# fp32 products for the output projection and the second expert layer's down projection, with new orders

**Profiler page.** The page is one execution under the profiler, slowest core; times in us unless marked ns, Lnnn a source line. Parts: engine busy times, 40 slices in busy tenths (PEclk is TensorE's granted clock), DMA queues, the critical chain, the costliest instruction groups (busy, mean ns, idle before and its releaser), DMA issues.

```text
span 179.4 us, 4074 instructions; the slowest of 8 cores (178.6 to 179.4 us)
## 1 busy us (share of the span) xinstructions
PE 166.2 (93%) x1306; PEld 141.8 (79%) x1306; DVE 157.6 (88%) x492; ACT 118.0 (66%) x314; POOL 103.3 (58%) x137
## 2 busy tenths in 40 slices
PE   7789999999999999998999999999799898899980
PEld 6558868787798787797899999999557377889970
DVE  1389999989999999889669898999999969789995
ACT  2248999879958999993643464586123029999830
POOL 1227978987799756973436404760740724754761
PEclk9999999999999999999999999999999999999998
DMA  4896403034343001200000000000000000000002
GB/s 98 163 337 234 136 4 132 7 130 126 120 152 103 34 0 25 112 0 0 4 0 0 5 0 0 2 4 0 0 0 4 2 0 0 4 0 0 2 5 59
DMA packets 4165, 8.98 MB, mean 50 GB/s; under 512 B 432, under 2 KB 2096, under 8 KB 4144
## 3 DMA queue, kind: packets, MB, share of 16 engines
q1 hardware_dynamic: 3568, 8.45, 15.4%
q10 hardware_dynamic: 576, 0.26, 0.5%
HBM read 8.45 MB, written 0.26 MB: 49 GB/s over the span
## 4 chain that ended last, share of the span: by engine, by line
PE 70%; DVE 11%; ACT 5%; DMA 4%; issue 4%; POOL 2%; SPq 0%; POOLq 0%; DVEq 0%
PE bank L178 19%; PE bank L173 11%; PE bank L574 9%; PE bank L561 8%; PE bank L543 7%; PE bank L661 5%; DMA raw<-in_w_qkv 4%; PE bank L669 3%; PE bank L717 2%; ACT b_part L1091 1%; DVE stats L1556 1%; ACT L1081 1%; ACT silu L1081 1%; DVE kv L1929 1%; PE bank L647 1%
## 5 line engine op out<-in xcount | busy, mean ns | idle before, releaser
L1405 POOL TENSOR_SCALAR probs<-probs,inv_sum 128x256 f32<-128x256 f32 x60 | 31.2, 537 | 9.0 <-DVE inv_sum L1677 9.0
L173 PE MATMUL bank<-yT_hi,up_hi 128*128 128x256 f32 x108 | 31.6, 293 | 0.9 <-DVE h L1853 0.7
L1043 ACT ACTIVATE probs<-bank,neg_max 128x256 f32<-128x256 f32 x64 | 30.1, 487 | 3.2 <-DVE neg_max L1672 2.9
L178 PE MATMUL bank<-yT_lo,up_hi 128*128 128x256 f32 x108 | 30.2, 280 | 0.6 <-DVE yT_lo L1586 0.6
L178 PE MATMUL bank<-yT_hi,up_lo 128*128 128x256 f32 x108 | 30.1, 279 | 0.0
L1424 POOL TENSOR_TENSOR hw_lo<-h,hw_hi 128x512 fp32r<-128x512 f32 (+1 forms) x16 | 18.1, 1144 | 10.8 <-ACT hw_hi L1156 7.0
L173 PEld LDWEIGHTS bank<-yT_hi,up_hi 128*128 128x128 f32 x108 | 20.3, 188 | 2.2 <-DVE h L1853 0.9
L1672 DVE TENSOR_REDUCE neg_max<-bank 128x2 f32<-128x512 f32 x32 | 21.4, 676 | 0.0
L178 PEld LDWEIGHTS bank<-yT_lo,up_hi 128*128 128x128 f32 x108 | 20.3, 188 | 0.8 <-DVE yT_lo L1586 0.8
L178 PEld LDWEIGHTS bank<-yT_hi,up_lo 128*128 128x128 f32 x108 | 20.3, 188 | 0.0
L1379 POOL TENSOR_TENSOR rstd_branch<-var_eps,const 128x2 f32<-128x2 f32 x8 | 6.2, 776 | 22.7 <-DVE var_eps L1565 22.7
(11 more groups left out here) (218 smaller groups left out, 501.8 us busy)
## 6 DMA issues: line engine op xcount, KB each, us to landing
raw<-in_w SPq DMA_DIRECT2D x9, 576.0 KB, 4.0
raw<-in_w_qkv SPq DMA_DIRECT2D x4, 256.0 KB, 8.2
raw<-in_w_out SPq DMA_DIRECT2D x1, 512.0 KB, 8.5
small<-in_small SPq DMA_DIRECT2D x1, 431.0 KB, 8.6
raw<-in_w_qkv SPq DMA_DIRECT2D x2, 192.0 KB, 8.0
const<-in_const SPq DMA_DIRECT2D x1, 269.0 KB, 8.6
x<-in_x SPq DMA_DIRECT2D x2, 128.0 KB, 5.6
out<-x SPq DMA_DIRECT2D x2, 64.0 KB, 1.6
```

Of the source, the lines that this page charges most:

```text
L173: pe.matmul(out, wh, xh, start=start, stop=False)
L178: ins = pe.matmul(out, lhs, rhs, start=False, stop=(stop and i == 1))
L1043: ins = act.activation(probs[:, u % 4, q * N:(q + 1) * N], at("score", u)[:, q * N:(q + 1) * N], ACT.Exp, bias=neg_max[:, u % 4, q:q + 1], ...
L1405: ins = pool.tensor_scalar(v, v, inv_sum[:, u % 4, q:q + 1], 1.0, ALU.mult, ALU.mult)
```

**Starting point.**

- time, median: 181.78 us
- the profiled execution: its own time: 181.2 us
- its span on the slowest core: 179.4 us
- TensorE (PE) busy: 166.2 us, 93% of the span
- VectorE (DVE) busy: 157.6 us, 88%
- ScalarE (ACT) busy: 118.0 us, 66%
- GpSimd (POOL) busy: 103.3 us, 58%
- chain that ended last: PE 70%, DVE 11%, ACT 5%, DMA 4%, issue 4%, POOL 2%

**Reference program.**

```python
x = x + _layernorm(_L0_attn_ref(_layernorm(x), w_qkv, w_out, b_out))   # 16 heads of 64, softmax
x = x + _layernorm(_L0_ffn_ref(_layernorm(x), sw1, sw2, sw3, ew1, ew2, ew3, rw, rb))  # 8 experts + shared, hidden 256, top 2
x = x + _layernorm(_L1_attn_ref(_layernorm(x), Wq, Wk, Wv, Wo, gw, sw))  # gated linear attention, 16 heads of 8
x = x + _layernorm(_L1_ffn_ref(_layernorm(x), gate_w, gate_b, We1, be1, We2, be2, We3, be3, ws1, ...))  # 16 experts + shared, inner 64, top 2 in 2 of 4 groups

# the output projection of the attention
out = out.transpose(0, 2, 1, 3).reshape(b, n, HEADS * DIM_HEAD)
return out @ w_out + b_out

# the second expert layer
h = jax.nn.silu(h1) * h3
yo = jnp.einsum('tei,eid->ted', h, We2) + be2
y = jnp.einsum('te,ted->td', combine, yo)
```

**Modification.** The output projection takes `o` and `wo` unsplit, in one fp32 matmul for each head pair; so does `down` in the second expert layer with `h` and its weights. The splits of `o`, `wo`, this layer's `h` and its down weights are gone, and both weights are loaded straight to their place instead of through `raw`. `o` is copied once, by ScalarE or VectorE. The reciprocals of the softmax's sums are made for a head pair at once (16 instead of 32). The lists of steps of all engines, `HOMES` and `BY` are new.

```diff
-CHUNKS0, CHUNKS1 = 3 * STEPS[0] * P // CHUNK, 3 * STEPS[1] * P // CHUNK
+CHUNKS0, CHUNKS1 = 3 * STEPS[0] * P // CHUNK, 2 * STEPS[1] * P // CHUNK
...
-           ("q", slice(INNER // 2, INNER)), ("k", slice(3 * INNER // 2, 2 * INNER)),
-           ("o", slice(3 * INNER, 7 * INNER // 2)), ("o", slice(7 * INNER // 2, 4 * INNER))]
+           ("q", slice(INNER // 2, INNER)), ("k", slice(3 * INNER // 2, 2 * INNER))]
...
-        down_w = [hi_lo(sb, f"down{layer}", [P, STEPS[layer], P]) for layer in range(2)]
+        down_w = [hi_lo(sb, "down0", [P, STEPS[0], P]), sb("down1", [P, STEPS[1], P])]
...
-            raw = asb("raw", [P, 4 * INNER])
-            wq, wk, wo = (hi_lo(asb, k, [P, PAIRS, P]) for k in ("wq", "wk", "wo"))
+            raw = asb("raw", [P, SLOTS * CHUNK])
+            wq, wk = (hi_lo(asb, k, [P, PAIRS, P]) for k in ("wq", "wk"))
+            wo = asb("wo", [P, PAIRS, P])
...
-            o = [hi_lo(asb, f"o{i}", [P, N]) for i in range(2)]
+            o = [asb(f"o{i}", [P, N]) for i in range(2)]
...
-            sp.dma_start(raw[:, 3 * INNER:], a["w_out"]).then_inc(w_loaded[8], 16)
+            sp.dma_start(wo[:, :, :].rearrange("p s n -> p (s n)"), a["w_out"]).then_inc(wo_loaded, 16)
...
+                if j == SLOTS:
+                    sp.dma_start(down_w[1][:, :, :].rearrange("p s n -> p (s n)"), a["w1"][:, CHUNKS1 * CHUNK:]).then_inc(down1_loaded, 16)
...
             def project_out(g):
                 n, p = divmod(g, PAIRS)
-                pe.wait_ge(o_hi_done, g + 1)
-                weights_ready(*ready("w_lo", 8 + p // (PAIRS // 2)))
+                pe.wait_ge(*ready("o", g))
+                weights_ready(wo_loaded, 16)
                 if p == 0:
                     take("sum", n, until=[(outT_done, BACK_NO[1, n] + 1)])
-                product(pe, at("sum", n)[:, 0:N], [k[:, p, :] for k in wo], [k[:, :] for k in o[g % 2]],
-                        start=(p == 0), stop=(p == PAIRS - 1), x_low=[(o_lo_done, g + 1)]).then_inc(proj_out_done, 1)
+                pe.matmul(at("sum", n)[:, 0:N], wo[:, p, :], o[g % 2][:, :], start=(p == 0), stop=(p == PAIRS - 1)).then_inc(proj_out_done, 1)
...
             def down(m):
                 layer, n, j = MOE[m]
-                pe.wait_ge(*ready("h_hi", m))
+                pe.wait_ge(*(h_made(m) if layer else ready("h_hi", m)))
                 if j == 0:
                     take("down", layer, n, until=[(outT_done, BACK_NO[(2, 4)[layer], n] + 1)])
                 b = at("down", layer, n)[:, 0:N]
...
+                if layer:
+                    weights_ready(down1_loaded, 16)
+                    for i, s in enumerate(GROUPS[1][j]):
+                        ins = pe.matmul(b, down_w[1][:, s, :], h[m % H_RING][:, i * N:(i + 1) * N], start=(s == 0),
+                                        stop=(s == STEPS[1] - 1))
                 else:
...
-            def inverse_sums(u):
-                dve.wait_ge(exp_done, u + 1)
-                dve.reciprocal(inv_sum[:, u % 4, :], row_sum[:, u % 4, :]).then_inc(inv_done, 1)
-
-            def o_lo(g):
-                dve.wait_ge(o_hi_done, g + 1)
-                dve.tensor_tensor(o[g % 2][1][:, :], at("o", g)[:, 0:N], as32(o[g % 2][0][:, :]), ALU.subtract).then_inc(o_lo_done, 1)
+            def inverse_sums(g):
+                dve.wait_ge(exp_done, 2 * g + 2)
+                s = slice(2 * (g % 2), 2 * (g % 2) + 2)
+                dve.reciprocal(inv_sum[:, s, :], row_sum[:, s, :]).then_inc(inv_done, 1)
+
+            def o_copy(g):
+                dve.wait_ge(pv_done, g + 1)
+                if g >= 2:
+                    dve.wait_ge(proj_out_done, g - 1)
+                dve.tensor_copy(o[g % 2][:, :], at("o", g)[:, 0:N]).then_inc(made("o", g), 1)
...
-            def h_lo_half(m):
-                dve.wait_ge(*ready("h_hi", m))
-                dve.wait_ge(down_done, m - W_RING + 1)
-                dve.tensor_tensor(h_w[m % W_RING][1][:, 0:N], h[m % H_RING][:, 0:N], as32(h_w[m % W_RING][0][:, 0:N]), ALU.subtract)\
-                    .then_inc(h_lo_half_done, 1)
```

The lists of steps, `HOMES` and `BY` make up most of the rest of the diff. A stretch of TensorE's list in the last layer:

```diff
...
-            gate_map(24)
-            down(20)
             gate_map(25)
-            up_a(27)
+            down(23)
             gate_map(26)
-            up_b(27)
-            down(21)
-            down(22)
-            down(23)
+            transpose_back(4, 0)
             gate_map(27)
-            down_bias(1)
             down(24)
-            transpose_back(4, 0)
             down(25)
             down(26)
+            down_bias(1)
             down(27)
             transpose_back(4, 1)
```

More of the change, by code:

```diff
@@ L149 @@
-USUAL = {"v": "act", "yT32": "act", "t": "act", "chunk": "act", "h_hi": "act", "h_lo": "pool", "probs": "pool", "piece": "pool",
+HOMES = {("warm",): 4, ("y", 0, 0): 2, ("qk", 0): 3, ("score", 0): 7, ("score", 1): 4, ("v", 0, 0): 2, ("v", 0, 1): 5,
[3 rows of a table added]
+         ("o", 1): 5, ("score", 10): 7, ("score", 11): 4, ("score", 12): 2, ("score", 13): 3, ("t", 6): 2,
[6 rows of a table added]
+         ("score", 22): 0, ("score", 23): 5, ("score", 24): 2, ("score", 25): 1, ("back", 1, 0): 4, ("t", 19): 0,
+         ("t", 20): 7, ("o", 8): 5, ("o", 9): 6, ("qk", 13): 3, ("qk", 14): 4, ("t", 21): 0, ("t", 22): 0,
+         ("score", 26): 5, ("score", 27): 1, ("score", 28): 0, ("score", 29): 1, ("t", 23): 7, ("y", 1, 0): 6,
[5 rows of a table added]
+         ("map", 4): 1, ("a", 6): 4, ("back", 1, 1): 2, ("down", 0, 0): 6, ("b", 6): 2, ("map", 5): 3, ("a", 7): 5,
[5 rows of a table added]
+         ("map", 16): 3, ("b", 17): 2, ("map", 17): 5, ("proj", 0, 0): 4, ("proj", 0, 1): 1, ("cum", 0): 4,
+         ("back", 2, 1): 1, ("keep", 19): 3, ("keep", 15): 7, ("cross", 0, 1): 2, ("cross", 0, 0): 3, ("keep", 14): 5,
+         ("state", 0, 0, 0): 4, ("keep", 17): 4, ("state", 0, 0, 1): 5, ("state", 0, 1, 0): 0, ("y", 2, 1): 6,
+         ("state", 0, 1, 1): 7, ("proj", 1, 0): 4, ("proj", 1, 1): 1, ("oT", 0): 6, ("cum", 1): 5, ("keep", 16): 3,
+         ("cross", 1, 1): 3, ("out", 0): 5, ("state", 1, 0, 0): 1, ("state", 1, 0, 1): 2, ("state", 1, 1, 0): 6,
+         ("state", 1, 1, 1): 5, ("keep", 18): 3, ("oT", 1): 7, ("cross", 1, 0): 1, ("y", 3, 0): 0, ("out", 1): 2,
[4 rows of a table added]
+         ("a", 26): 6, ("map", 24): 0, ("map", 25): 1, ("a", 27): 3, ("map", 26): 3, ("b", 27): 5, ("down", 1, 1): 7,
+         ("map", 27): 0, ("back", 4, 0): 6, ("back", 4, 1): 5}
@@ L150 @@
+USUAL = {"v": "act", "o": "act", "yT32": "act", "t": "act", "chunk": "act", "h_hi": "act", "h_lo": "pool", "probs": "pool", "piece": "pool",
          "outer": "pool", "fold": "pool", "w_hi": "act", "w_lo": "pool"}
@@ L287, in build @@
         const_loaded, small_loaded = sem("const_loaded"), sem("small_loaded")
-        w_loaded = [sem(f"w_loaded{i}") for i in range(9)]
+        w_loaded, wo_loaded = [sem(f"w_loaded{i}") for i in range(8)], sem("wo_loaded")
         chunk_loaded = [sem(f"chunk_loaded{i}") for i in range(SLOTS)]
@@ L328, in chunk_parts @@
             i, r = divmod(j, CHUNKS0 // 3) if layer == 0 else (j - CHUNKS0, 0)
-            w = (up_w[layer] + [down_w[layer]])[i]
+            w = (up_w[layer] + [down_w[0]])[i]
             return [k[:, 9 * r:9 * r + 9, :].rearrange("p s n -> p (s n)") for k in w]
@@ L338, in w_part @@
             which, cols = W_PARTS[i]
-            w = {"q": wq, "k": wk, "v": wv, "o": wo}[which][low]
+            w = {"q": wq, "k": wk, "v": wv}[which][low]
             c0 = cols.start % INNER
@@ L364, in over_raw @@
         def over_raw(i, m):
-            return latest("piece", *range(3 * CHUNKS0, 3 * CHUNKS0 + OVER_RAW[i][m])) if m < W_RING else ()
+            return latest("piece", *range(3 * CHUNKS0 - 3, 3 * CHUNKS0 + min(OVER_RAW[i][m], 3 * CHUNKS1))) if m < W_RING else ()
         def home(what, *key):
@@ L807, in _ @@
-            project_v(1, 3)
-            scores(11)
-            scores(12)
-            transpose_back(1, 0)
+            mix(6)
+            transpose_probs(14)
+            transpose_probs(15)
+            project_qk(10)
+            project_out(4)
+            project_out(5)
+            project_qk(11)
+            transpose_probs(16)
+            mix(7)
+            scores(10)
+            scores(11)
+            transpose_probs(17)
+            project_out(6)
+            project_out(7)
+            project_qk(12)
@@ L811, in _ @@
+            transpose_probs(18)
+            transpose_back(1, 0)
+            project_qk(13)
+            project_v(1, 1)
             transpose_probs(19)
             transpose_probs(20)
+            scores(12)
             mix(8)
             mix(9)
-            project_qk(13)
+            transpose_probs(21)
+            project_v(1, 2)
             project_qk(14)
-            transpose_probs(21)
             transpose_probs(22)
+            transpose_y(1, 0)
+            transpose_probs(23)
@@ new lines, in _ @@
+            up_a(2)
+            transpose_probs(28)
+            up_b(1)
+            project_out(11)
+            up_b(2)
```

(381 more changed lines are left out.)

599 lines of the change are left out of this document (213 added, 386 removed), and 46 rows, old and new, of the table HOMES.

**After the run.** The kernel now needs 1.2% more time.

The changed kernel takes 183.90 us (183.80 to 184.13) against 181.76 us: 1.012 times as long, 95% interval 1.010 to 1.014. Its profiled execution took 183.96 us, with a span of 181.9 us on the slowest core.

What follows compares the result with a forecast made beforehand. The prediction took TensorE to bound the kernel through the attention and VectorE's chain to bound the end. Its terms, +1.3 − 1.0 + 1.4 − 3.0 = −1.3 us, led from 181.8 to 180.5 us, range 177.7 to 182.9.

Steps and rivals of the forecast that it cites:

- Price of the products: On TensorE, each fp32 product costs 0.08 us more: 1.3 us for 16 output projections, 1.4 us for 18 down products.
- Gain in the middle: Between 80.29 and 83.67 us, where the chain runs over VectorE, its lighter load gives 1.0 us back.
- Gain at the end: From 168.6 us the chain is VectorE's; without the high and low parts before the last products, 3.0 us less.
- the strongest way to the other side: Last stretch: TensorE already the limit, freed engines buy nothing, 2.7 us dearer products show, bank waits lose 1.5 us: 186.0 us.

**Why the prediction was wrong.**

The forecast was a gain, 180.5 us with a range of 177.7 to 182.9 us; the kernel took 183.9 us, 1.2% longer than before. That the difference would be within 2% held.

The main cause of the measured outcome: the relief of VectorE and ScalarE at the end, which was to pay for the dearer products, was worth 0.2 us and not 3.0, because TensorE was full in that stretch as well. So the price of 34 fp32 products on TensorE was left largely unpaid. With both products in fp32, their splits gone, the old orders kept and one wait that lets VectorE finish `y`, the last layer's input of the second sequence, ahead of a GpSimd product, the kernel took 184.47 us, 1.43% (1.09 to 1.77%) more than before. In the changed kernel itself this is one part of two. With TensorE's old cost put back for all 34 products it took 182.81 us instead of 183.90, so the price carries 1.1 us of its loss of 2.1 us; the other 1.0 us comes with the new orders.

Step by step:

- **Price of the products: right.** I put it at 0.08 us each, 1.3 us for 16 output projections and 1.4 us for 18 down products. Giving the down products TensorE's old cost, with all else left, took 1.5 us off (183.75 to 182.28 us) and 1.6 us in a second pair (182.39 to 180.83 us). The projections cost 1.3 us in the traces of two kernels that differ in them; by the times it is 2.0 us, and the rest is the last store, which landed later on the slowest core. In the changed kernel, with its new orders, less of the price shows: all 34 products at TensorE's old cost gave back 1.1 us, 1.0 us of it in the attention and first expert layer.
- **Gain in the middle, 1.0 us: the place and the size held, the reason did not.** I expected it between 80.29 and 83.67 us, where the chain runs over VectorE, from VectorE's lighter load, of which I had named `o`'s subtractions and the reciprocals. With those still there, only the down splits gone and TensorE's cost unchanged, the part up to the third layer was already 0.8 us shorter (110.6 instead of 111.4 us): VectorE's split of an up weight took 0.56 us instead of 1.42, as GpSimd no longer split down weights beside it. Taking `o`'s subtractions away as well brought nothing that shows: that stage then grew by 1.3 us, the full price of 16 projections. The number was luck in part.
- **Gain at the end, 3.0 us: this step failed.** I read the last VectorE pieces of the chain and VectorE's 18.62 busy us of the last 21.40 as a bound that would fall away with the splits. In the kernel without the down splits, at TensorE's old cost and with `y` not held up, the last layer took 27.2 us instead of 27.4: the term of 3.0 us was 0.2 us. TensorE had been full beside VectorE. In the kernel before, on core 6, both are busy nearly throughout in this stretch:

```profile
165.00:170.00 5.00, 5.00 (x43) 4.82 (x43) 4.94 (x14) 4.26 (x12) 2.95 (x4) 1.00 0.01 2
```

A chain of waits follows one path where two are equally long. On core 6, the slowest, it went over VectorE from 168.63 us on. On cores 0, 2, 3, 4 and 5 of the same execution, with spans within 0.8 us of it, it stays on TensorE up to the last down product; core 0:

```profile
171.08 0.23 PE bank L669 x2
171.32 0.22 PE bank L591 x2
171.53 0.49 PE bank L661 x4
172.03 0.24 PE bank L669 x2
172.27 0.01 issue
```

With the middle and the end at their measured sizes the sum is 1.3 − 0.8 + 1.4 − 0.2 = +1.7 us, or 183.5 us. The old orders with both products and the one wait came to +1.6 us by their stages on core 0; in their time of 184.47 us the last store's 0.9 us on the slowest core comes on top of that.

The new orders reach nearly the same time (1.012 against 1.0143, the intervals overlap) by other parts. On core 0 they save 1.1 us in attention and first expert layer (110.7 against 111.8 us), lose 1.1 us in the linear attention (29.0 against 27.9), and their last layer takes 29.9 us against 28.6 us.

What I had named as the strongest way to the other side was this one: TensorE as the limit of the last stretch, the freed engines buying nothing, all of the dearer products showing. That is what the end did. I priced it at 186.0 us, with no gain in the middle and 1.5 us lost to bank waits, and gave too little weight to it.

**A second cause, which I had not thought of**, is a hold-up of VectorE by GpSimd. It cost 1.4 us in the old orders with the down splits removed: with one wait more, ahead of one GpSimd product, that kernel went from 183.75 to 182.39 us, and from 182.28 to 180.83 us at TensorE's old cost. On core 0 it was 0.9 us; the rest shows only on cores whose granted clock fell behind it. One of the two instructions that write `y` had taken 1321 ns instead of 334 and ended with GpSimd's product. The Trainium skill, SBUF — State Buffer, "Who interferes with whom", has this as an exclusive lock: a VectorE instruction with two SBUF inputs, or in a 2-port mode, and a GpSimd instruction that reads SBUF block each other for the whole instruction, whichever began first going first. The traces agree: `gate_b`, two small VectorE instructions that write the last layer's gates (two SBUF inputs, 128x32), took 1118 to 1317 ns beside GpSimd's products and 177 to 193 ns where it wasn't held. In the changed kernel it cost 0.8 us: the last layer took 29.9 us on the cores where both `gate_b` were held and 29.1 us where only the first was. A wait that kept GpSimd's products behind `gate_b` gave no time back (183.85 us), as it started them 0.8 us later.

What stays open is how the new orders' last layer comes to 29.9 us, 2.5 us more than before. The second held `gate_b` is 0.8 us of it, and TensorE's old cost gave back 0.3 us on core 0. The second sequence's input reaches the layer 3.4 us later than before (156.44 instead of 153.08 us), with the linear attention's last copy 2.9 us later (148.44 instead of 145.57 us); that this is the rest was not tried, nor was the linear attention's 1.1 us, which is the same at either cost of the products.

**What to carry to other kernels.**

Where two engines are both full in a stretch (5.00 and 4.94 us of 5 here), don't count on work taken from one until the other is shown to have slack, whatever engine the chain of waits names: here it bought 0.2 us. Look at the chain of the other cores, which may take the other path. A split into three cheap products is a trade of TensorE's time against the others', and one fp32 product (0.43 us against 0.35 us here) can pay only where TensorE waits. When a step is taken out of GpSimd's list, look at what then starts earlier and which VectorE instruction it will run beside. It works both ways: one such change gave 0.8 us back here, another cost 0.9 us and more.

**What the runs showed of the hardware.**

- The hold-up differs by core within one execution. In the changed kernel, both `gate_b` instructions were held on cores 0, 2, 3, 4 and 6, whose spans are 181.4 to 181.9 us, and only the first on cores 1, 5 and 7, with 180.6 to 181.2 us. So moving a step by a fraction of a microsecond can lose more than it saves: with the gates' write moved ahead the last layer took 29.6 us on six cores and 31.2 us on cores 1 and 2.
- An idle stretch of TensorE can cost clock on some cores. With both products in the old orders, TensorE was busy 3.38 of 5 us from 150 us on core 6, and the granted clock was 0.66 in the next 5 us, that is partly the lower of its two levels, 1.2 GHz instead of 2.4; core 0, with 3.12 of 5 us, kept 1.00. The last layer took 30.7 us on core 1, where the clock fell too, and 29.3 us on core 0. In the kernel before both stretches were at 1.00. With the wait that spares `y` and both products still in fp32, TensorE was busy 3.8 to 4.2 us of the same 5, and every core kept 1.00 in both stretches.
